# Second layer norm's weight and bias: by column on ScalarE in place of by row on VectorE

**Profiler page.** One profiled execution on the slowest core, in us unless ns is written; L12 is line 12 of the kernel. 1 busy time (PEld: TensorE's weight loads), 2 busy tenths in 40 slices (PEclk: granted clock), 3 DMA queues, 4 the chain that ended last, 5 costly groups with the idle time before them and its releaser, 6 DMA issues.

```text
span 929.6 us, 18535 instructions
## 1 busy us (share of the span) xinstructions
PE 834.9 (90%) x7366; PEld 477.7 (51%) x7366; DVE 663.2 (71%) x1086; ACT 561.8 (60%) x1012; POOL 514.7 (55%) x320
## 2 busy tenths in 40 slices
PE   2979999999989999999999999999678458999994
PEld 1758888785434444444444444444444325555552
DVE  5866778868758888888888888886755646576661
ACT  2455667777657666777777676766222237576670
POOL 3340010503968999999999999998233355111122
PEclk9999999999979999999999999999778559899997
DMA  7999529100650000000020000000002155644310
GB/s 185 180 194 180 92 55 292 37 1 3 145 128 1 2 2 2 2 1 2 1 92 2 2 2 2 1 1 2 1 23 97 49 183 190 233 155 141 135 38 26
DMA packets 86059, 66.93 MB, mean 72 GB/s; under 512 B 50669, under 2 KB 78664, under 8 KB 85973
## 3 DMA queue, kind: packets, MB, share of 16 engines
q1 hardware_dynamic: 80724, 51.58, 21.3%
q0 software_dynamic: 5248, 14.16, 6.4%
HBM read 44.80 MB, written 16.39 MB: 66 GB/s over the span
## 4 chain that ended last, share of the span: by engine, by line
PE 77%; DVE 5%; issue 5%; SPq 4%; POOL 3%; DMA 2%; ACT 2%; POOLq 0%; ACTq 0%; DVEq 0%
PE B L923 14%; PE B L937 14%; PE wide L802 8%; PE wide L906 8%; PE B L1119 7%; PE B L799 6%; PE wide L1105 5%; PE B L943 4%; SPq L500 3%; PE B L856 2%; PE wide L979 2%; POOL moe_x L711 1%; PE B L757 1%; DMA T<-moe_in 1%; POOL moe_in L695 1%
## 5 line engine op out<-in xcount | busy, mean ns | idle before, releaser
L1328 ACT ACTIVATE R<-B 128x512 f32<-128x512 f32 x512 | 275.2, 600 | 147.6 <-PE B L923 87.7
L1599 DVE TENSOR_REDUCE mx<-wide 128x2 f32<-128x1024 f32 x256 | 304.0, 1222 | 75.0 <-PE wide L906 73.3
L682 POOL TENSOR_TENSOR scratch<-scratch,R 128x1024 f32<-128x1024 f32 x135 | 319.9, 2370 | 17.4 <-ACT R L1328 8.0
L923 PE MATMUL B<-R 97*128 97x256 f16 x1024 | 161.2, 280 | 1.2 <-ACT R L1328 1.2
L937 PE MATMUL B<-R 128*32 128x256 f32 x2048 | 150.8, 393 | 0.0
L923 PEld LDWEIGHTS B<-R 97*128 97x128 f16 x1024 | 79.3, 99 | 103.6 <-ACT R L1328 51.7
L802 PE MATMUL wide<-R,scratch 128*128 128x257 f16 x768 | 127.2, 275 | 0.0
L799 PE MATMUL B<-R 128*128 128x258 f16 x512 | 98.9, 275 | 10.5 <-DVE scratch L1475 5.2
L718 POOL DMA_INDIRECT out_dram<-R x32 | 30.7, 958 | 114.8 <-DVE R L1740 107.5
L802 PEld LDWEIGHTS wide<-R,scratch 128*128 128x128 f16 x768 | 75.3, 98 | 10.1
L937 PEld LDWEIGHTS B<-R 128*32 128x32 f32 x2048 | 48.5, 110 | 59.5 <-ACT R L1328 32.2
(11 more groups left out here) (177 smaller groups left out, 1098.9 us busy)
## 6 DMA issues: line engine op xcount, KB each, us to landing
R<-in_L_ffn_w_dram SPq DMA_DIRECT2D x16, 1024.0 KB, 7.3
R<-in_adj_dram POOLq DMA_DIRECT2D x16, 512.0 KB, 9.5
moe_x<-blank SPq DMA_DIRECT2D x1, 3212.5 KB
moe_in<-blank SPq DMA_DIRECT2D x1, 3200.0 KB
R<-moe_x SPq DMA_DIRECT2D x8, 385.5 KB
R<-scratch SPq DMA_DIRECT2D x24, 128.0 KB, 2.4
T<-moe_in SPq DMA_DIRECT2D x8, 384.0 KB
XI<-in_x_dram SPq DMA_DIRECT2D x4, 512.0 KB, 5.2
```

Source lines behind the costliest of these rows:

```text
L682: nc.gpsimd.tensor_tensor(p_sum[:, u % 2], PT[:, SUM_KT[0] % PTK, :] if i == 1 else p_sum[:, u % 2], PT[:, SUM_KT[i] % PTK, :], ALU.add).t ...
L923: ins = mm(B[SCORE_BANK[m % 3]][:, j * UQ:(j + 1) * UQ], k_stack[0:HROWS + 1, h, kt * P:(kt + 1) * P], q_stack[0:HROWS + 1, h, c * UQ:(c + ...
L1328: A(PT[:, kt % PTK, pair * 2 * UQ:(pair + 1) * 2 * UQ], B[SCORE_BANK[m % 3]], ACT.Exp, scale=SCALE).then_inc(p_made, 1)
L1599: v.tensor_reduce(mx[:, :, :].rearrange("p (r j q) a -> p r q a j", r=2, j=2)[:, k // 8, k // 4 % 2, k % 4, :], slot_of(u, k)[:, :].rearra ...
```

**Starting point.**

| what | value |
|---|---|
| median of 3 runs | 938.79 us (933.11 to 940.04) |
| the profiled execution | 931.36 us, span 929.6 us |
| TensorE matmul busy | 834.9 us (90%) |
| VectorE busy | 663.2 us (71%) |
| ScalarE busy | 561.8 us (60%) |
| GpSimd busy | 514.7 us (55%) |
| granted TensorE clock, mean | 0.943 of full speed |

**Task.**

```python
x = x + ctx @ wo + bo
h2 = _layernorm(x, ln2_g, ln2_b)      # (x - mean) * rsqrt(var + eps) * g + b
moe_out = _moe(h2.reshape(-1, D), router_w, router_b, w1, b1, w2, b2)
return x + moe_out.reshape(B, S, D)
# _moe: the router picks 2 of 8 experts for each token, each expert takes the
# first 410 tokens that chose it
probs = jax.nn.softmax(xf @ router_w + router_b, axis=-1)
_, topk_idx = jax.lax.top_k(probs, TOP_K)
for i in range(N_EXPERTS):
    ...
    hi = jax.nn.gelu(xi @ w1[i] + b1[i], approximate=False)
    yi = hi @ w2[i] + b2[i]
    out = out.at[sel].set(yi, mode='drop')
```

**Patch.** ln2's weight and bias are loaded as columns (one value to a partition, `ln2`) and no longer spread over 128 rows. VectorE's two passes over each tile, one for centring and weight, one for deviation and bias, become one that normalises alone. Weight and bias are applied where ScalarE copies transposed rows out of PSUM: for the router in `keep_h2`, for the experts in `x_hi`. There ScalarE writes the rows twice, in float16 and in float32 (`xe32`), and VectorE takes the low half from the float32 copy in SBUF instead of from PSUM.

```diff
-                for i, b in enumerate((bo, ln2_g, ln2_b)):
-                    sp.dma_start(rows[:, i, :], b.rearrange("(o d) -> o d", o=1).to_broadcast((P, D))).then_inc(bias_in, 16)
+                sp.dma_start(bo_bc[:, :], bo.rearrange("(o d) -> o d", o=1).to_broadcast((P, D))).then_inc(bias_in, 16)
...
+                for i, b in enumerate((ln2_g, ln2_b)):
+                    sp.dma_start(ln2[:, i, :], column(b)).then_inc(bias_in, 16)
...
                 for k in range(KT):
                     act.wait_ge(turned, 16 + KT * c + k + 1)
-                    A(xT[:, k, ts], B[2 + k][:, 0:wide_of(c) * P], ACT.Copy).then_inc(turned_kept, 1)
+                    A(xT[:, k, ts], B[2 + k][:, 0:wide_of(c) * P], ACT.Identity, bias=ln2[:, 1, k:k + 1],
+                      scale=ln2[:, 0, k:k + 1]).then_inc(turned_kept, 1)
...
                 for k in range(KT):
                     act.wait_ge(xe_turned, 2 * e + k + 1)
-                    A(xeT[e % 2][:, 0, k, :], B[k][:, 0:CAP], ACT.Copy).then_inc(xe_hi, 1)
+                    A(xeT[e % 2][:, 0, k, :], B[k][:, 0:CAP], ACT.Identity, bias=ln2[:, 1, k:k + 1],
+                      scale=ln2[:, 0, k:k + 1]).then_inc(xe_hi, 1)
+                    A(xe32[:, k, :], B[k][:, 0:CAP], ACT.Identity, bias=ln2[:, 1, k:k + 1],
+                      scale=ln2[:, 0, k:k + 1]).then_inc(xe_kept, 1)
...
-                for t in tiles:
-                    v.scalar_tensor_tensor(out=N2[:, t, :], in0=Z[:, t, :], scalar=mv[:, t, 0:1], in1=rows[:, 1, :],
-                                           op0=ALU.subtract, op1=ALU.mult).then_inc(centred, 1)
...
                 for t in tiles_of(c):
-                    dve.wait_ge(centred, t + 1)
-                    v.scalar_tensor_tensor(out=N2[:, t, :], in0=N2[:, t, :], scalar=rstd[:, 0, t:t + 1], in1=rows[:, 2, :],
-                                           op0=ALU.mult, op1=ALU.add).then_inc(normed, 1)
+                    normalise(N2, Z, t).then_inc(normed, 1)
...
                     dve.wait_ge(xe_hi, 2 * e + k + 1)
-                    v.tensor_tensor(xeT[e % 2][:, 1, k, :], B[k][:, 0:CAP], xeT[e % 2][:, 0, k, :],
+                    dve.wait_ge(xe_kept, 2 * e + k + 1)
+                    v.tensor_tensor(xeT[e % 2][:, 1, k, :], xe32[:, k, :], xeT[e % 2][:, 0, k, :],
                                     ALU.subtract).then_inc(xe_lo, 1)
```

More of the change, by code:

```diff
@@ L108, in gnn_moe_kernel @@
         rw = sb("rw", [P, KT, EXPERTS])
-        rows = sb("rows", [P, 3, D])
+        bo_bc = sb("bo_bc", [P, D])
         b_gcn = sb("b_gcn", [P, D + 2])
@@ L113, in gnn_moe_kernel @@
         cols = sb("cols", [P, 5, KT])
+        ln2 = sb("ln2", [P, 2, KT])
         b1c = sb("b1c", [P, EXPERTS, FT])
@@ L153, in gnn_moe_kernel @@
         yT = scratch[:, 2048:2048 + KT * CAP].rearrange("p (k n) -> p k n", k=KT)
+        xe32 = scratch[:, 0:KT * CAP].rearrange("p (k n) -> p k n", k=KT)
         gt = sb("gt", [P, QUAD, 8])
@@ L258, in gnn_moe_kernel @@
         x2_made = sem("x2_made")
-        centred = sem("centred")
         normed = sem("normed")
@@ L274, in gnn_moe_kernel @@
         xe_hi = sem("xe_hi")
+        xe_kept = sem("xe_kept")
         xe_in = [sem(f"xe_in{i}") for i in range(2)]
@@ L660, in bias_z @@
                 pool.wait_ge(z_made, t + 1)
-                nc.gpsimd.tensor_tensor(Z[:, t, :], Z[:, t, :], rows[:, 0, :], ALU.add).then_inc(z_biased, 1)
+                nc.gpsimd.tensor_tensor(Z[:, t, :], Z[:, t, :], bo_bc[:, :], ALU.add).then_inc(z_biased, 1)
             for m in range(16):
@@ L1590, in _ @@
             dve.wait_ge(vo_done, 1)
-            v.tensor_tensor(rows[:, 0, :], B[6][:, 0:D], rows[:, 0, :], ALU.add).then_inc(vo_kept, 1)
+            v.tensor_tensor(bo_bc[:, :], B[6][:, 0:D], bo_bc[:, :], ALU.add).then_inc(vo_kept, 1)
             def read_max(u, k):
```

**Forecast.** TensorE was taken to bound the kernel, other engines counting only where it waits for them. 1.5 us won in the norm less 0.5 us lost in the experts made 1 us faster: 937.5 us, range 931 to 942.

**Effect.** Run time went down by 0.78%.

The changed kernel took 926.99 us (median of 10 runs, 924.18 to 934.47); the kernel before, on the same chip, 935.43 us (10 runs, 930.66 to 940.04). The ratio is 0.9922, 95% interval 0.9893 to 0.9952: about 7 us faster, 4 to 10 by the interval (the two medians lie 8.4 us apart). A second set beside the first three experiments gave 927.12 us (12 runs) against 932.48 us (29 runs), ratio 0.9917 (0.9884 to 0.9950).

A forecast was written before the change was run, and what follows sets the result against it.

The forecast's parts named there:

- the term for VectorE: Second layer norm: sixteen VectorE passes of 0.42 us removed, counted as 1.5 us won because TensorE partly fills the waits.
- the wait of 3.67 us before 791.34 us: Experts: TensorE idles there for DMA anyway, so the extra 0.6 us of ScalarE copies at expert 0 costs nothing.
- The prediction's own sum before its discount, 2.7 us: Layer norm: VectorE's gain over the chunks, 2.7 us, before allowing for TensorE filling part of the waits with attention.
- the second chunk's first pass: Layer norm, chunk 1: all four removed passes, 1.67 us, stand on VectorE's path and are won.
- the third chunk: Layer norm, chunk 2: about 0.8 us of the four removed passes stands out beyond GpSimd's 0.9 us.
- ScalarE's copies: Expert turnovers: transposed-row work grows from 0.89 to some 2.3 us; low halves end near 822.2 us, needed at 822.4.
- The 0.5 us put down as lost: Sum's loss term, with at most 0.2 us lost in each of seven expert turnovers from ScalarE's added row copies.
- The addition per copy: ScalarE's row copies: bias and scale make a 128x512 copy about 0.08 us dearer, 0.68 against 0.60 us.
- The rival, two table loads at each turnover and some 15 us slower: Experts: Identity outside Gelu's table brings two 1.28 us loads per row group, 2.2 us a turnover, 954 us; little weight.

The follow-up runs named there:

- the first three experiments: The changed kernel with VectorE's two passes put back (932.54 us), with the experts' old row copies (932.29 us), and again with nothing edited (927.12 us).
- the four kernels with the smaller loads: The changed kernel (926.99 us), and it with VectorE's two passes put back (932.54), the experts' old row copies (932.29), or expert 2's row load moved earlier (926.03).
- all eight traces: Two each of the kernel before and the changed one; one each with two passes back, old expert copies, and either kernel with expert 2's load moved.

**Why the prediction missed.**

The prediction was 937.5 us, 1 us faster, range 931 to 942; measured were 926.99 us, 7 us faster. Of the 10.5 us between the two, 3.4 are the starting point: it was 938.79 us, the median of three runs, and ten runs of the kernel before have 935.43. The rest is the gain. The direction held; the main term was missing, and the term for VectorE came near its size for partly wrong reasons.

**The main cause.** The largest part of the gain came from TensorE's wait for the rows of expert 2: 3.67 and 3.96 us in two traces of the kernel before, 0.96 and 0.44 us in two of the changed one. Behind the long wait TensorE ran its next ten microseconds at a granted clock of 0.72 and 0.68, behind the short one at 1.00; in the kernel before, eight transposes and 48 matmuls then took 2.20 and 10.23 us, in the changed one, at full clock, 1.37 and 8.52, 2.5 us less. The rows themselves were there 2.1 to 2.5 us sooner, counted from expert 0's transposes. VectorE's shorter work in the norm adds 2.5 us. The price of the wait is shown by runs: with the load of expert 2's rows issued earlier and nothing else edited, the kernel before fell from 932.64 to 926.75 us (ratio 0.9932, 0.9900 to 0.9964), and the changed kernel by nothing measurable (0.9919 to the kernel before, against 0.9922 and 0.9917 without the move). The Trainium skill says in "TensorE: Matmul & The Clock Gate", Part 1, that the array has two clocks, 1.2 and 2.4 GHz, and falls to the lower after idling. The traces of this case agree: the clock fell at the four long waits (3.67 to 4.56 us, granted clock 0.68 to 0.83 in the ten microseconds behind) and at none of the four short or absent ones (0 to 0.96 us, 1.00). That the wait carries most of the gain is shown; what in the change shortened it is read from traces and not shown.

**The failed step.** The prediction saw the wait of 3.67 us before 791.34 us and used it only to say that expert 0's extra copies cost nothing, being hidden in it. That much was right: expert 0's first matmul waits 2.33 us instead of 1.31, and the wait takes up the difference; it shows only where the wait is gone, with the load moved in both kernels (170.2 us for the experts against 169.3). But the prediction took the arrival of the rows as fixed, and the wait as mere slack, and put its change at nothing. It was a wait on the path, whose two ends both move: it ended 2.1 to 2.5 us sooner, and TensorE reached it 0.6 to 1.0 us later. And a wait costs more than its length where the clock falls behind it; the granted clock of 0.95 for 790 to 860 us was there to be seen in the trace before.

**VectorE's pass: counted as 1.5 us, measured 2.5 us.** With one pass the stretch from first residual sum to last slots took 93.8 to 94.8 us in four traces, with two passes 95.1 to 97.9 us in four. The prediction's own sum before its discount, 2.7 us, lies close to that by luck, as errors in it cancel. The norm goes through its tiles in five chunks. It took all 1.67 us of the second chunk's first pass as won; only 0.57 us came, since GpSimd's power, now beside a sum of VectorE over 128x1024 values, stretched from 1.19 to 1.94 us. It took 0.8 us in the third chunk, where 0.34 came, and counted nothing for the first, where 0.58 came. It left out that the remaining pass is cheaper, 1.38 against 1.67 us for four tiles, worth 1.2 us over sixteen. And it cut the sum to 1.5 us because TensorE would fill the gaps with attention; counted chunk by chunk the traces give 3.0 us, and the whole stretch 2.5, so little of such a discount is to be seen. On the stretching of the power beside VectorE, the Trainium skill's "SBUF — State Buffer", Who interferes with whom, says that a VectorE instruction with two SBUF inputs contends with a GpSimd instruction that reads SBUF, over a shared port that acts as an exclusive lock. The trace agrees in the main: the power of 128x4 values takes 1.04 us alone, and beside the sum it ended 0.89 us after the sum's end, 1.94 us in all.

**ScalarE's copies: right that they are covered, too cheap.** Predicted were 2.3 us of row copies at a turnover from one expert to the next, with the weights' low halves done at 822.2 us against a need at 822.4; measured, at an earlier turnover, 2.4 us, done at 782.14, needed at 782.32. The 0.5 us put down as lost there did not show. The addition per copy was put at 0.08 us for 512 columns, from a form with one column operand. The copy of 410 columns went from 0.50 to 0.69 us, with two. "ScalarE: Activation LUTs", What ACT_TABLE_LOAD costs, in the Trainium skill gives 93 ns for each such pointer operand; twice that, an estimate, is 0.19 us, and the trace agrees. What the prediction didn't ask is what else a later stretch of weight halves (VectorE's passes that make the weights' low halves) would touch: it moved off one or both of the two scatters of GpSimd that had taken 1.87 and 1.97 us in it instead of 0.97.

**The rival, two table loads at each turnover and some 15 us slower**, didn't come: one load for Gelu, as before.

**Left open.** With VectorE's two passes put back and the new copies kept, the kernel took 932.54 us, ratio 0.9987; by the account above the shorter wait alone should have brought some 4 us. In its one trace the wait was 4.20 us and the clock behind it 0.83, for two reasons: expert 2's rows took 13.9 us from the issue of the loads ahead of them, against 11.8 and 12.7 us in the two traces of the changed kernel, and TensorE reached the wait 33.5 us after expert 0's transposes and not 34.5 and 34.8, as its clock came back sooner (48 matmuls of expert 0 in 10.15 us against 11.09 and 11.42). Whether the two passes have a part in that, or whether it is the spread of a few runs, was not settled. The mirror run, with one pass and the old copies (932.29 us, ratio 0.9974), kept the long wait, 4.56 us; its interval (0.9941 to 1.0008) allows the 2.5 us of the pass and also nothing. So the sizes of the two parts rest on a few traces, while the total rests on 22 runs. The collision of scatters and weight halves was not tried by a run of its own.

A second thing was not tried. Of 60 timed executions of the two kernels with the old loads at the start (the kernel before, and the same with the load moved), 19 had a mean granted clock of 0.938 or less; of 54 of the four kernels with the smaller loads, 4 had. With its ten such executions set aside, the kernel before has a mean span of 929.3 us against 924.9 us of the twelve runs of the changed kernel beside it, 4.4 us and not 7.3. From the norm's first residual sum to the end the traces give 6.1 to 7.5 us, so where those executions lose their time, and whether the smaller loads have a part in it, is open.

**What to carry to other kernels.**

A wait of the bounding engine is a term of the sum, with two ends that a change may move, and with the clock behind it; ask of every change whether it shortens such a wait before using the wait as cover. When an engine's work is moved later, look at what the other engines do in the old place and in the new: here, by the traces, more work on ScalarE moved VectorE's burst off one or both of the GpSimd scatters that it had doubled. And a wait that a small reordering removes should be removed by that: one load issued earlier brought the kernel before nearly all that the change did.

**What the hardware showed that was not expected.**

- GpSimd's indirect DMA instruction takes 0.97 us at the least, and 1.86 to 1.99 us when it begins inside VectorE's scalar_tensor_tensor passes of 128x1024 with two SBUF inputs (float32 and float16), in all eight traces; the last two scatters of normalised rows, ahead of the first expert, are such ones in every trace. The Trainium skill's "SBUF — State Buffer", Who interferes with whom, infers for tensor_tensor with two SBUF inputs that it does not stall a DMA, since descriptor generation needs another interface; beside scalar_tensor_tensor passes with two SBUF inputs these traces show the instruction slowed to twice its time, and the measurement decides.
- GpSimd's power on 128x4 values takes 1.04 us alone, 1.12 to 1.21 us beside the centring passes and 1.86 to 1.94 us beside VectorE's sum of 128x1024.
- The same attention code runs at a granted clock of 0.96 or 0.98 in different executions, and the start of the layer norm lies between 647.4 and 654.5 us in the eight traces. Means over runs see this spread: 10 of 29 executions of the kernel before had a mean clock of 0.933 to 0.937 and spans of 936 to 939 us, the others 927 to 931 us.
